# First feed-forward gate of a two-layer transformer block: three narrow matmuls a tile become two

## The chip, the cores and the metric

The kernel runs on one core of one Trainium2 chip. The metric is the device time of one execution in microseconds (us). Three runs of the kernel before gave 350.19, 350.59 and 351.41 us, a median of 350.59 us.

## The reference, cut to what matters

The model has two layers, each of them cross attention and a feed-forward part with a layer norm ahead of either. The change is about the gate of the first feed-forward part, which is a mixture of experts whose experts share one pair of weights:

```
x = x + tanh(g_xattn[0]) * cross_attention_0(layernorm(x), ctx)
x = x + tanh(g_ffn[0])   * ffn_0(layernorm(x), Wg, w1, w2)
x = x + tanh(g_xattn[1]) * cross_attention_1(layernorm(x), ctx, mask)
x = x + tanh(g_ffn[1])   * ffn_1(layernorm(x), Wg, bias, W1, W2, W3, Ws1, Ws2, Ws3)

ffn_0:  logits = xs @ Wg            # (tokens, 128) @ (128, 8)
        gates  = softmax(logits); the two largest of a token are taken,
        out    = (g1 + g2) / max(g1 + g2, eps) * (relu(xs @ w1) @ w2)
```

x holds 4 x 512 tokens of 128 numbers. Since all experts share w1 and w2, what the first gate does to the output is one factor a token. ffn_1 has eight experts of its own and a gate of 8 columns too; its logits are made from the transposed side. All is float32.

## The kernel before, in words

The 2048 tokens are cut into 4 units (u) of 512 tokens, each of 4 tiles (k) of 128 tokens. Five engines run hand-written streams of instructions that meet only at semaphores; each engine takes its stream in order, so the order in the code is the order of the queue.

A product of float32 matrices is split: an operand is a high part (rounded to the f32r type of the TensorE) and a low part (what was lost), and `product` (lines 1022 to 1027) adds three matmuls in PSUM: high times high (L1025), a mixed one (L1026), the other mixed one (L1027). `xth` and `xtl` hold the transposed tokens as high and low part, `ff0h` and `ff0l` the weights of the first feed-forward part: 512 columns of w1, 512 of w2 (from W20), 8 of the first gate (WG0) and 128 of the second gate (WG1), of which 120 are zeros that pad it to a full bank.

Stages: setup and attention 0 (to about 42 us), feed-forward 0 (42 to 82 us), attention 1 (82 to 130 us), feed-forward 1 with its experts (130 us to the end; the middle three rounds are a hardware loop). In attention 0 GpSimd (POOL) runs `attention(0)`: a multiply (L394) and a subtraction (L399) of 128x512 a step, between them `inverse_std` (L369) and, in steps 4 to 7, the four parts of `split_low_0` (L376) that make the low part of the weights, cut as `PLAIN0` says. ScalarE rounds the high parts (L463, L464).

Feed-forward 0 is a loop over g = 4u + c, c being one of 4 chunks of the hidden size. In unit u the TensorE queue holds: at c = 0 `transpose_x(u + 5)` (L1041; the tokens of the next unit), `gate_logits(u)` (lines 1194 to 1203: `product` for each of 4 tiles, so 12 matmuls of 8 columns into the PSUM bank AUX), and for u of 1 or more `transpose_back(u - 1)` (L1053); then for each c `down0(g)` (L1190 to L1192) and `up0(g + 3)` (L1025 to L1027, 512 columns); `make_g1` (L1213) after c = 1; `make_vw1` (L1219) after c = 3. `up0` of a new unit waits for `xt_lo`, the low part of that unit's tokens.

The VectorE queue holds, for each g, `act_lo` (L928), and around it: at c = 1 `top_two(u, 0)` (lines 747 to 758: scale the logits L751, `max` a tile L755, copy the largest L757, subtract it L758); at c = 2 `weighted_residual(u - 1)` (L778), `transposed_low(u + 5)` (L794, which releases `xt_lo`), and `top_two(u, 1)` (L762 to L764); at c = 3 `top_two(u, 2)` and `(u, 3)` (L766 to L772). Inside `top_two` a helper `link` lets VectorE wait for its own last result; `gate_step` counts these steps, TOP_STEPS = 9 a unit, and `gate_logits(u)` waits for 9u of them before it overwrites AUX. ScalarE makes the exponentials (L626) between `top_two` 0 and 1.

The second gate is made by `gate_logits_t` (lines 1341 to 1345): the weights are stationary, 128 columns with the padding, the tokens move, 512 columns. It runs once in the tail of attention 1 and three times in the expert loop.

Of the kernel before, what the change touches and what calls it, by code (L numbers as in the profile page):

```python
# [35 lines left out]
UNITS, TILES = 4, 16  # L36
PER_UNIT = TILES // UNITS
# [4 lines left out]
DFF0 = 512  # L42
CH0 = DFF0 // ROWS
EXPERTS = 8
# [17 lines left out]
W20 = DFF0  # L62
WG0 = W20 + CH0 * D
WG1 = WG0 + EXPERTS
FF0COLS = WG1 + ROWS
PLAIN0 = ((W20, W20 + 172), (W20 + 172, W20 + 344), (W20 + 344, WG0), (WG1, FF0COLS))
LNS = 3 * UNITS
EPS = 1e-5
F32_EPS = 1.1920928955078125e-07
# [3 lines left out]
def flamingo_kernel(nc, x, ctx_wk0, wv0, wq0t, wo0, wkv1, square_w, small, bout, mask, ff0, ew,  # L73
                    gate_scratch, out):
    f32, f32r, bf16 = mybir.dt.float32, mybir.dt.float32r, mybir.dt.bfloat16
    ALU, ACT, AX = mybir.AluOpType, mybir.ActivationFunctionType, mybir.AxisListType

    ctx = ExitStack()
    with ctx:
        def sb(name, shape, dt=f32):  # L80
            return ctx.enter_context(nc.sbuf_tensor(name, shape, dt))

        def sem(name):
            return ctx.enter_context(nc.semaphore(name))
# [6 lines left out]
        ff0h = sb("ff0h", [ROWS, FF0COLS], f32r)  # L91
        ff0l = sb("ff0l", [ROWS, FF0COLS], f32r)
# [3 lines left out]
        xth = sb("xt_hi", [ROWS, UNITS * UTOK], f32r)  # L96
        xtl = sb("xt_lo", [ROWS, UNITS * UTOK], f32r)
# [16 lines left out]
                                    for n in (6, 7, 8, 9))  # L114
# [6 lines left out]
        raw = [ew_raw[:, 0], ew_raw[:, 1]] + [arena[:, 6 * UTOK + n * PER_LOAD * CCOLS:6 * UTOK + (n + 1) * PER_LOAD * CCOLS]  # L121
                                              for n in range(3)]
# [6 lines left out]
                 for t in (v[:, 0:2].rearrange("p b n -> p (b n)"), v[:, 2:4].rearrange("p b n -> p (b n)"))]  # L129
# [23 lines left out]
        rs = sb("rs", [ROWS, LNS + 1, PER_UNIT])  # L153
# [19 lines left out]
        XT, AUX, OT, OB = BANK[0], BANK[1], BANK[6], BANK[7]  # L173


        fl, fs = (AUX[:, n * PER_UNIT * EXPERTS:(n + 1) * PER_UNIT * EXPERTS].rearrange("p (k e) -> p k e", k=PER_UNIT)
                  for n in (1, 2))
        f4 = AUX[:, 3 * PER_UNIT * EXPERTS:3 * PER_UNIT * EXPERTS + 4 * PER_UNIT].rearrange("p (i k) -> p i k", i=4)


        def gate_scratch_at(n):
            return XT[:, n * PER_UNIT * EXPERTS:(n + 1) * PER_UNIT * EXPERTS].rearrange("p (k e) -> p k e", k=PER_UNIT)

        lg, lt, lp = (gate_scratch_at(n) for n in range(3))
        l4 = XT[:, 3 * PER_UNIT * EXPERTS:3 * PER_UNIT * EXPERTS + 2 * PER_UNIT].rearrange("p (i k) -> p i k", i=2)


        in_k0, in_wq0, in_wo0, in_wv0 = sem("in_k0"), sem("in_wq0"), sem("in_wo0"), sem("in_wv0")
# [3 lines left out]
        raw_rounded, raw_split = sem("raw_rounded"), sem("raw_split")  # L192
# [28 lines left out]
        gate_ps, gate_sb, gate_step = sem("gate_ps"), sem("gate_sb"), sem("gate_step")  # L221
        glT_ps, glT_sb, gl_ps, chain = sem("glT_ps"), sem("glT_sb"), sem("gl_ps"), sem("gate_chain")
# [32 lines left out]
        TAIL_GATES = {17: (0, 1, 2), 18: (3, 4, 5, 6, 7)}  # L255

        LN_AT, C_AT = 10, 3
        TOP_STEPS = 9

        HBANK = BANK[2:5]  # L260

# [92 lines left out]
        def _(pool):  # L354
# [17 lines left out]
            def split_low_0(part):  # L372
                w = slice(*PLAIN0[part])
                if part == 0:
                    pool.wait_ge(raw_rounded, 1)
                last = nc.gpsimd.tensor_tensor(ff0l[:, w], raw[0][:, w], ff0h[:, w].bitcast(f32), ALU.subtract)  # L376
                if part == 3:
                    last.then_inc(raw_split, 1)
# [76 lines left out]
        def _(act_e):  # L455
# [4 lines left out]
            def round_high(n):  # L460
                act_e.wait_ge(in_ew[n], 16)
                if n == 0:
                    nc.scalar.activation(ff0h[:, W20:WG0], raw[0][:, W20:WG0], ACT.Copy)  # L463
                    nc.scalar.activation(ff0h[:, WG1:], raw[0][:, WG1:FF0COLS], ACT.Copy).then_inc(raw_rounded, 1)  # L464
                else:
                    nc.scalar.activation(ewh[:, (n - 1) * PER_LOAD:n * PER_LOAD, :],
                                         raw[RAW_OF[n]][:, 0:PER_LOAD * CCOLS].rearrange("p (c n) -> p c n", c=PER_LOAD),
                                         ACT.Copy).then_inc(raw_rounded, 1)
# [213 lines left out]
        def _(dve):  # L682
            count = [0]

            def link(ins):

                count[0] += 1
                ins.then_inc(gate_step, 1)
                dve.wait_ge(gate_step, count[0])
# [47 lines left out]
            def centred_low(part):  # L737
                dve.wait_ge(w1_hi, part + 1)
                w = slice(0, DFF0) if part == 0 else slice(WG0, WG0 + EXPERTS)
                nc.vector.tensor_tensor(ff0l[:, w], AUX[:, 0:DFF0 if part == 0 else EXPERTS], ff0h[:, w].bitcast(f32),  # L740
                                        ALU.subtract).then_inc(w1_lo, 1)

            def spread(col, n=EXPERTS):
                return col.to_broadcast([ROWS, PER_UNIT, n])


            def top_two(u, part):
                if part == 0:
                    dve.wait_ge(gate_ps, u + 1)
                    dve.wait_ge(ln_inv, UNITS + u + 1)  # L750
                    nc.vector.tensor_tensor(fl, AUX[:, 0:PER_UNIT * EXPERTS].rearrange("p (k e) -> p k e", k=PER_UNIT),  # L751
                                            spread(rs[:, UNITS + u, :, None]), ALU.mult).then_inc(gate_sb, 1)
                    dve.wait_ge(gate_sb, u + 1)
                    for k in range(PER_UNIT):
                        last = nc.vector.max(fs[:, k, :], fl[:, k, :])  # L755
                    link(last)
                    link(nc.vector.tensor_copy(g4[:, 0, :], fs[:, :, 0]))  # L757
                    nc.vector.tensor_tensor(gq[:], fs, spread(g4[:, 0, :, None]), ALU.subtract).then_inc(gate_sub, 1)  # L758
                if part == 1:

                    dve.wait_ge(gate_exped, u + 1)
                    nc.vector.reduce_sum(f4[:, 1, :], ge[:, :, 0:2], AX.X)  # L762
                    link(nc.vector.reduce_sum(f4[:, 0, :], ge[:], AX.X))
                    link(nc.vector.reciprocal(g4[:, 2, :], f4[:, 0, :]))  # L764
                if part == 2:
                    link(nc.vector.tensor_tensor(f4[:, 2, :], f4[:, 1, :], g4[:, 2, :], ALU.mult))  # L766
                    link(nc.vector.tensor_scalar(f4[:, 3, :], f4[:, 2, :], F32_EPS, None, ALU.max))
                if part == 3:
                    link(nc.vector.reciprocal(g4[:, 5, :], f4[:, 3, :]))
                    link(nc.vector.scalar_tensor_tensor(f4[:, 0, :], f4[:, 2, :], tg[:, 2:3], g4[:, 5, :],  # L770
                                                        ALU.mult, ALU.mult))
                    link(nc.vector.tensor_tensor(w0[:, u % 2, :], f4[:, 0, :], rs[:, UNITS + u, :], ALU.mult))  # L772
# [134 lines left out]
            for n in range(2):  # L907
                dve.wait_ge(g_hi[0], n + 1)
                v = GL[0][:].rearrange("p b (h i j) -> p b h i j", h=4, i=2)[:, :, :, n, :]
                w = GH[0][:].bitcast(f32).rearrange("p b (h i j) -> p b h i j", h=4, i=2)[:, :, :, n, :]  # L910
# [110 lines left out]
        def _(pe):  # L1021
            def product(out_, hi_lo, moving):

                (h, l), (mh, ml) = hi_lo, moving
                nc.tensor.matmul(out_, h, mh, start=True, stop=False)  # L1025
                nc.tensor.matmul(out_, h, ml, start=False, stop=False)  # L1026
                return nc.tensor.matmul(out_, l, mh, start=False, stop=True)  # L1027
# [102 lines left out]
            for h in range(HEADS[0]):  # L1130
                rows = slice(h % 2 * 64, h % 2 * 64 + 64)
                last = nc.tensor.matmul(BANK[6 + h % 2][:, (h // 2) * ROWS:(h // 2 + 1) * ROWS],
                                        wq0_sb[rows, h // 2, :], kT0[rows, h // 2, :], start=True, stop=True)
            last.then_inc(g_ps[0], 1)
            pe.wait_ge(in_kv1, 16)
            for n in range(2):
                last = nc.tensor.matmul(BANK[3][:, n * ROWS:(n + 1) * ROWS], wkv1_sb[:, n, :], ctx_sb, start=True,
                                        stop=True)
# [55 lines left out]
            def gate_logits(u):  # L1194

                if u >= 1:
                    pe.wait_ge(gate_step, u * TOP_STEPS)
                w = slice(WG0, WG0 + EXPERTS)
                for k in range(PER_UNIT):
                    tok = slice(u * UTOK + k * ROWS, u * UTOK + (k + 1) * ROWS)  # L1200
                    last = product(AUX[:, k * EXPERTS:(k + 1) * EXPERTS], (xth[:, tok], xtl[:, tok]),
                                   (ff0h[:, w], ff0l[:, w]))
                last.then_inc(gate_ps, 1)


# [43 lines left out]
            for g in range(UNITS * CH0):  # L1249
                u, c = divmod(g, CH0)  # L1250
# [5 lines left out]
                last = down0(g)  # L1256
# [82 lines left out]


            def gate_logits_t(n, bank):
                w = slice(WG1, FF0COLS)
                xs = bass.ds(n * UTOK, UTOK)
                pe.wait_ge(xt_lo, n + (3 * UNITS + 1))
                product(bank[:], (ff0h[:, w], ff0l[:, w]), (xth[:, xs], xtl[:, xs])).then_inc(glT_ps, 1)

            def gate_logits_back(n):
                for k in range(PER_UNIT):
# [115 lines left out]
```

## Time and profile before

| what | value |
|---|---|
| median of 3 runs | 350.59 us (350.19 to 351.41) |
| profiled execution, its own time | 347.99 us |
| span of that execution, first to last instruction | 345.7 us |
| TensorE busy | 321.1 us, 93% |
| VectorE busy | 245.2 us, 71% |
| GpSimd busy | 213.7 us, 62% |
| ScalarE busy | 207.9 us, 60% |

The profile's times are microseconds from the span's start unless marked ns. PE is TensorE's matmul, PEld its weight load, DVE VectorE, ACT ScalarE, POOL GpSimd. A matmul's duration in the trace is longer than the step to the next one, since matmuls overlap in the array: what a matmul costs a busy queue is the distance from its start to the next start. The same holds, by a few hundredths of a microsecond, for VectorE.

### The profile page before, as it was taken

The page shows a single profiled execution, that of the slowest core. Times are in us where ns is not written, and L with a number is a line of the kernel's source. Part 1 is how long each engine was busy: PE and PEld are TensorE (multiplying, and loading weights), DVE is VectorE, ACT ScalarE, POOL GpSimd, SP SyncE. Part 2 cuts the span into 40 slices and gives each one's busy share as a digit, 9 for nine tenths or more (in the row PEclk, how much of TensorE's full clock was granted, in tenths as well). Part 3 has the DMA queues.
Part 4 walks back from the last instruction along what each step waited for, and adds up shares of the span by engine and source line. Part 5 has one row for each costly group of instructions (what it writes and reads, how often), then busy time and mean ns, then how long its engine had stood idle before and what let it go on. Part 6 is the DMA issues. An engine that isn't in the chain of part 4 may idle for free.

```text
span 345.7 us, 5436 instructions
## 1 busy us (share of the span) xinstructions
PE 321.1 (93%) x1700; PEld 259.9 (75%) x1700; DVE 245.2 (71%) x633; ACT 207.9 (60%) x373; POOL 213.7 (62%) x186
## 2 busy tenths in 40 slices
PE   4979789998799988999999999999999999999994
PEld 4668667786688986887787887777888777888872
DVE  3889697767889775666876765877666777656663
ACT  2587665664677864765555675555575555655561
POOL 3399679875898933755653655544665554665660
PEclk9999999999999999999999999999999999999999
DMA  7400264000000006200016000007000008100000
GB/s 236 172 1 3 73 239 160 11 2 0 0 2 1 2 1 195 91 0 1 2 66 219 30 0 0 0 20 259 36 0 0 0 2 265 48 2 2 0 2 30
DMA packets 8791, 18.76 MB, mean 54 GB/s; under 512 B 1123, under 2 KB 1348, under 8 KB 8772
## 3 DMA queue, kind: packets, MB, share of 16 engines
q1 hardware_dynamic: 8484, 18.00, 15.4%
q10 hardware_dynamic: 288, 0.52, 0.4%
q8 instruction: 10, 0.16, 0.2%
q14 instruction: 9, 0.07, 0.1%
HBM read 17.40 MB, written 1.11 MB: 54 GB/s over the span
## 4 chain that ended last, share of the span: by engine, by line
PE 46%; DVE 18%; issue 17%; POOL 12%; ACT 4%; DMA 2%; POOLq 1%; DVEq 0%; ACTq 0%
POOL arena L442 8%; PE bank L1025 7%; PE bank L1027 7%; PE bank L1026 7%; PE bank L1309 4%; PE bank L1311 3%; PE bank L1310 3%; PE bank L1107 2%; DVE ssum L812 2%; POOL arena L394 2%; DVE bank L899 2%; DVE smax L804 2%; PE bank L1091 1%; DVE xt_lo L794 1%; DVE act_lo L928 1%
## 5 line engine op out<-in xcount | busy, mean ns | idle before, releaser
L899 DVE TENSOR_TENSOR bank<-arena,bank 128x512 f32<-128x512 f32 x96 | 66.6, 694 | 63.4 <-POOL arena L442 62.6
L575 ACT ACTIVATE arena<-bank 128x512 f32<-128x512 f32 x96 | 57.4, 598 | 59.7 <-PE bank L1027 59.3
L442 POOL TENSOR_TENSOR arena<-arena 128x512 f32<-128x512 f32 (+1 forms) x48 | 62.0, 1293 | 46.4 <-ACT arena L575 46.4
L1025 PE MATMUL bank<-xt_hi,ewh 128*128 (+1 forms) x192 | 76.3, 398 | 0.0
L1027 PE MATMUL bank<-xt_hi,ewl 128*128 (+1 forms) x192 | 75.4, 393 | 0.0
L1026 PE MATMUL bank<-xt_lo,ewh 128*128 (+1 forms) x192 | 74.8, 390 | 0.0
L636 ACT ACTIVATE act_hi<-bank 128x512 fp32r<-128x512 f32 x96 | 57.5, 598 | 20.0 <-DVE bank L899 15.3
L1004 DVE TENSOR_TENSOR act_lo<-bank,act_hi 128x512 fp32r<-128x512 f32 x96 | 65.6, 684 | 0.4
L1309 PE MATMUL bank<-act_hi,ewh 128*128 128x512 f32 x96 | 39.5, 411 | 3.6 <-DVE act_lo L1004 3.6
L1027 PEld LDWEIGHTS bank<-xt_hi,ewl 128*128 128x128 f32 x192 | 36.0, 188 | 8.1
L1026 PEld LDWEIGHTS bank<-xt_lo,ewh 128*128 128x128 f32 x192 | 36.1, 188 | 7.7
L1025 PEld LDWEIGHTS bank<-xt_hi,ewh 128*128 128x128 f32 x192 | 36.1, 188 | 7.3
L442 POOL TENSOR_TENSOR arena<-arena,g_hi 128x512 f32<-128x512 f32 x16 | 20.7, 1296 | 30.3 <-ACT arena L575 21.0
L1311 PE MATMUL bank<-act_hi,ewl 128*128 128x512 f32 x96 | 37.7, 393 | 0.0
L1310 PE MATMUL bank<-act_lo,ewh 128*128 128x512 f32 x96 | 37.5, 390 | 0.0
L399 POOL TENSOR_TENSOR arena<-arena,smax 128x512 f32<-128x512 f32 x24 | 25.2, 1048 | 11.9 <-DVE smax L804 11.7
L442 POOL TENSOR_TENSOR arena<-arena,g_lo 128x512 f32<-128x512 f32 x16 | 20.8, 1299 | 11.7 <-ACT arena L575 11.7
L1309 PEld LDWEIGHTS bank<-act_hi,ewh 128*128 128x128 f32 x96 | 18.0, 188 | 12.2 <-DVE act_lo L1004 9.2
L394 POOL TENSOR_TENSOR arena<-arena,srec 128x512 f32<-128x512 f32 x24 | 25.1, 1048 | 1.2 <-DVE srec L817 1.2
L1107 PE MATMUL bank<-vw,arena 128*128 128x128 f32 x192 | 25.4, 275 | 0.0
L1107 PEld LDWEIGHTS bank<-vw,arena 128*128 128x128 f32 x192 | 23.4, 192 | 0.1
L1091 PE MATMUL bank<-square_sb,arena 128*128 128x128 f32 x96 | 15.0, 278 | 6.9 <-POOL arena L394 6.9
(167 smaller groups left out, 564.7 us busy)
## 6 DMA issues: line engine op xcount, KB each, us to landing
arena<-gate_scratch SPq DMA_DIRECT2D x16, 256.0 KB, 5.9
ew_raw<-ew_dram SPq DMA_DIRECT2D x4, 576.0 KB, 4.1
arena<-ew_dram SPq DMA_DIRECT2D x4, 576.0 KB, 4.4
g_hi<-gate_scratch SPq DMA_DIRECT2D x8, 256.0 KB, 3.5
g_lo<-gate_scratch SPq DMA_DIRECT2D x8, 256.0 KB, 4.3
vw<-gate_scratch SPq DMA_DIRECT2D x4, 256.0 KB, 5.2
out_dram<-X SPq DMA_DIRECT2D x4, 256.0 KB, 2.1
X<-x_dram SPq DMA_DIRECT2D x3, 256.0 KB, 4.9
```

What stands on the lines that cost most here:

```text
L442: nc.gpsimd.tensor_tensor(silu[0:rows, r, :], silu[0:rows, r, :], wb[n][0:rows, :], ALU.mult).then_inc(silu_gated, 1)
L575: nc.scalar.activation(silu[:, j % 3, :], hbank(j)[:], ACT.Silu).then_inc(silu_done, 1)
L636: nc.scalar.activation(acth[:, j % 3, :], vbank(j)[:], ACT.Copy).then_inc(act_hi, 1)
L899: nc.vector.tensor_tensor(vbank(j)[:], silu[:, j % 3, :], vbank(j)[:], ALU.mult).then_inc(act_done, 1)
L1004: nc.vector.tensor_tensor(actl[:, j % 3, :], vbank(j)[:], acth[:, j % 3, :].bitcast(f32), ALU.subtract).then_inc(act_lo, 1)
L1025: nc.tensor.matmul(out_, h, mh, start=True, stop=False)
L1026: nc.tensor.matmul(out_, h, ml, start=False, stop=False)
L1027: return nc.tensor.matmul(out_, l, mh, start=False, stop=True)
L1107: last = nc.tensor.matmul(o, PT[t % 8][:, n * nch + c, :], VW[i][:, u * nch + c, :], start=(c == 0), stop=(c == nch - 1))
L1309: nc.tensor.matmul(OT[:], ewh[:, c, w], acth[:, r, :], start=(c == 0), stop=False)
L1310: nc.tensor.matmul(OT[:], ewh[:, c, w], actl[:, r, :], start=False, stop=False)
L1311: last = nc.tensor.matmul(OT[:], ewl[:, c, w], acth[:, r, :], start=False, stop=(c == NG - 1))
```

## The change

Feed-forward 0's gate: the low part of the 8 gate columns is no longer kept in `ff0l` but in `ff0h`, 16 columns behind the high part, so that one view with two blocks of 8 columns (`wg0_pair`) covers both. A tile's logits are then made by one matmul of the high tokens with all 16 columns and one of the low tokens with the 8 high columns, which adds to the first half. VectorE sums the two halves with a `reduce_sum` over a view of 4 tiles x 8 experts x 2 halves, which goes ahead of the scaling in `top_two(u, 0)` with a `link` of its own, so TOP_STEPS becomes 10. The scratch views in AUX move up, since the logits now take 64 columns.

The place of the low part is taken from the padding of the second gate. So the second gate's weights are no longer padded: the rounding on ScalarE (L464) and the last part of the split on GpSimd (L376) handle 8 columns in place of 128, and `gate_logits_t` has 8 stationary columns and writes 8 rows of its bank in place of 128.

```diff
+WG1_END = WG1 + EXPERTS
+WG0L = WG0 + 2 * EXPERTS
+PLAIN0 = ((W20, W20 + 172), (W20 + 172, W20 + 344), (W20 + 344, WG0), (WG1, WG1_END))
...
+        logit_pairs = AUX[:, 0:2 * PER_UNIT * EXPERTS]
+        wg0_pair = ff0h[:, WG0:WG0 + 4 * EXPERTS].rearrange("p (a b) -> p a b", a=2)[:, :, 0:EXPERTS]
...
-        TOP_STEPS = 9
+        TOP_STEPS = 10
...
-                    nc.scalar.activation(ff0h[:, WG1:], raw[0][:, WG1:FF0COLS], ACT.Copy).then_inc(raw_rounded, 1)
+                    nc.scalar.activation(ff0h[:, WG1:WG1_END], raw[0][:, WG1:WG1_END], ACT.Copy).then_inc(raw_rounded, 1)
...
+                low = ff0l[:, w] if part == 0 else ff0h[:, WG0L:WG0L + EXPERTS]
+                nc.vector.tensor_tensor(low, AUX[:, 0:DFF0 if part == 0 else EXPERTS], ff0h[:, w].bitcast(f32),
...
-                    nc.vector.tensor_tensor(fl, AUX[:, 0:PER_UNIT * EXPERTS].rearrange("p (k e) -> p k e", k=PER_UNIT),
-                                            spread(rs[:, UNITS + u, :, None]), ALU.mult).then_inc(gate_sb, 1)
+                    link(nc.vector.reduce_sum(fl, logit_pairs.rearrange("p (k a e) -> p k e a", k=PER_UNIT, a=2), AX.X))
+                    nc.vector.tensor_tensor(fl, fl, spread(rs[:, UNITS + u, :, None]), ALU.mult).then_inc(gate_sb, 1)
...
-                    last = product(AUX[:, k * EXPERTS:(k + 1) * EXPERTS], (xth[:, tok], xtl[:, tok]),
-                                   (ff0h[:, w], ff0l[:, w]))
+                    both = logit_pairs[:, 2 * k * EXPERTS:2 * (k + 1) * EXPERTS]
+                    nc.tensor.matmul(both.rearrange("p (a e) -> p a e", a=2), xth[:, tok], wg0_pair, start=True, stop=False)
+                    last = nc.tensor.matmul(both[:, 0:EXPERTS], xtl[:, tok], ff0h[:, WG0:WG0 + EXPERTS], start=False,
+                                            stop=True)
...
-                w = slice(WG1, FF0COLS)
+                w = slice(WG1, WG1_END)
-                product(bank[:], (ff0h[:, w], ff0l[:, w]), (xth[:, xs], xtl[:, xs])).then_inc(glT_ps, 1)
+                product(bank[0:EXPERTS, :], (ff0h[:, w], ff0l[:, w]), (xth[:, xs], xtl[:, xs])).then_inc(glT_ps, 1)
```

## Rows read from the trace of the kernel before

**Rows 1.** Windows by stage: span; busy us (count) of PE, PEld, DVE, ACT, POOL; PEclk; DMA.

```profile
15.00:42.00 27.00, 22.28 (x195) 19.39 (x194) 21.71 (x69) 21.15 (x45) 23.24 (x26) 1.00 0.07 23
42.00:82.00 40.00, 37.30 (x201) 29.10 (x201) 31.45 (x133) 22.60 (x38) 32.11 (x19) 1.00 0.26 90
...
142.00:195.00 53.00, 52.52 (x235) 41.90 (x234) 37.60 (x82) 31.66 (x57) 29.27 (x23) 1.00 0.15 52
```

**Rows 2.** Chain that ended last, in unit 1: start us, us, what.

```profile
55.05 0.21 DVE bank L751
55.28 0.41 DVE bank L755 x4
...
57.74 0.61 DVE xt_lo L794
58.39 0.50 PE bank L1025
```

**Rows 3.** Who waited for whom, 42 to 82 us: us in total, times, longest us.

```profile
DVE bank L751 <- PE bank L1027: 6.8, 3, 2.3
```

**Rows 4.** PE's timeline, unit 1: first gate matmul, and the instruction after the twelfth.

```profile
53.53 0.25 PE L1025 MATMUL bank<-ff0h,xt_hi 128*128 128x8 f32 x1
...
54.87 0.65 PE L1053 MATMUL bank<-square_sb,oT 128*128 128x128 f32 x4
```

**Rows 5.** DVE's timeline, unit 0: `act_lo` and L751, with no idle time before it.

```profile
44.78 0.68 DVE L928 SCALAR_TENSOR_TENSOR act_lo<-bank,act_hi 128x512 fp32r<-128x512 f32 x1
45.38 0.19 DVE L751 TENSOR_TENSOR bank<-bank,rs 128x32 f32<-128x32 f32 x1
```

**Rows 6.** PE's timeline: unit 0's last gate matmul, and its waits for VectorE.

```profile
44.21 0.25 PE L1027 MATMUL bank<-ff0h,xt_lo 128*128 128x8 f32 x1
...
47.68 0.50 PE L1025 MATMUL bank<-xt_hi,ff0h 128*128 128x512 f32 x1 [0.87 <-DVE xt_lo L794]
...
69.09 0.50 PE L1025 MATMUL bank<-xt_hi,ff0h 128*128 128x512 f32 x1 [0.76 <-DVE xt_lo L794]
...
80.91 0.50 PE L1190 MATMUL bank<-act_hi,ff0h 128*128 128x512 f32 x1 [0.31 <-DVE act_lo L928]
```

**Rows 7.** DVE's timeline: the reduction L763 and the instruction that waits for it.

```profile
58.31 0.19 DVE L763 TENSOR_REDUCE bank<-ge 128x4 f32<-128x32 f32 x1
58.54 0.18 DVE L764 RECIPROCAL g<-bank 128x4 f32<-128x4 f32 x1
```

**Rows 8.** Groups by line and form (busy us, mean ns of one | idle before): DVE's long reduction.

```profile
L812 DVE TENSOR_REDUCE ssum<-arena 128x16 f32<-128x512 f32 x16 | 10.9, 681 | 3.4 <-ACT arena L541 3.3
```

**Rows 9.** The chain from 35.4 to 38 us.

```profile
35.45 0.42 POOL ff0l L376
35.88 1.02 POOL arena L394
...
36.94 0.66 PE bank L1091 x4
```

**Rows 10.** Groups by line and form: POOL's short instructions.

```profile
L376 POOL TENSOR_TENSOR ff0l<-ew_raw,ff0h 128x172 fp32r<-128x172 f32 x2 | 1.1, 545 | 0.0
...
L376 POOL TENSOR_TENSOR ff0l<-ew_raw,ff0h 128x128 fp32r<-128x128 f32 x1 | 0.5, 453 | 0.0
...
L362 POOL CAST mask_b<-X 128x128 fp32r<-128x128 f32 x1 | 0.3, 293 | 0.0
```

**Rows 11.** Groups by line and form: ACT's short copies in attention 0.

```profile
L464 ACT ACTIVATE ff0h<-ew_raw 128x128 fp32r<-128x128 f32 x1 | 0.3, 298 | 0.0
L482 ACT ACTIVATE ff0h<-bank 128x8 fp32r<-128x8 f32 x1 | 0.2, 168 | 0.0
```

**Rows 12.** PE's timeline in the expert loop: second gate's first matmul, and the fourth from it.

```profile
157.08 0.40 PE L1025 MATMUL bank<-xt_hi,ff0h 128*128 x1
...
157.78 0.39 PE L1025 MATMUL bank<-xt_hi,ewh 128*128 x1
```

**Rows 13.** Weight loads of 8 columns (ns min/median/max) and of 128 (mean ns).

```profile
L1356 PEld LDWEIGHTS bank<-square_sb,gw x16: 84/86/89, 128.4 to 280.6; 128*8 128x8 f32 x16
...
L1091 PEld LDWEIGHTS bank<-square_sb,arena 128*128 128x128 f32 x64 | 7.6, 140 | 5.3 <-POOL arena L394 2.2 <-ACT vw L590 1.6
```

More of the change, by code:

```diff
@@ L65 @@
 FF0COLS = WG1 + ROWS
-PLAIN0 = ((W20, W20 + 172), (W20 + 172, W20 + 344), (W20 + 344, WG0), (WG1, FF0COLS))
+WG1_END = WG1 + EXPERTS
+WG0L = WG0 + 2 * EXPERTS
+PLAIN0 = ((W20, W20 + 172), (W20 + 172, W20 + 344), (W20 + 344, WG0), (WG1, WG1_END))
+assert WG0L == WG1_END
 LNS = 3 * UNITS
@@ L176, in flamingo_kernel @@
         fl, fs = (AUX[:, n * PER_UNIT * EXPERTS:(n + 1) * PER_UNIT * EXPERTS].rearrange("p (k e) -> p k e", k=PER_UNIT)
-                  for n in (1, 2))
-        f4 = AUX[:, 3 * PER_UNIT * EXPERTS:3 * PER_UNIT * EXPERTS + 4 * PER_UNIT].rearrange("p (i k) -> p i k", i=4)
+                  for n in (2, 3))
+        f4 = AUX[:, 4 * PER_UNIT * EXPERTS:4 * PER_UNIT * EXPERTS + 4 * PER_UNIT].rearrange("p (i k) -> p i k", i=4)
         def gate_scratch_at(n):
@@ L739, in centred_low @@
                 w = slice(0, DFF0) if part == 0 else slice(WG0, WG0 + EXPERTS)
-                nc.vector.tensor_tensor(ff0l[:, w], AUX[:, 0:DFF0 if part == 0 else EXPERTS], ff0h[:, w].bitcast(f32),
+                low = ff0l[:, w] if part == 0 else ff0h[:, WG0L:WG0L + EXPERTS]
+                nc.vector.tensor_tensor(low, AUX[:, 0:DFF0 if part == 0 else EXPERTS], ff0h[:, w].bitcast(f32),
                                         ALU.subtract).then_inc(w1_lo, 1)
@@ L1197, in gate_logits @@
                     pe.wait_ge(gate_step, u * TOP_STEPS)
-                w = slice(WG0, WG0 + EXPERTS)
                 for k in range(PER_UNIT):
                     tok = slice(u * UTOK + k * ROWS, u * UTOK + (k + 1) * ROWS)
-                    last = product(AUX[:, k * EXPERTS:(k + 1) * EXPERTS], (xth[:, tok], xtl[:, tok]),
-                                   (ff0h[:, w], ff0l[:, w]))
+                    both = logit_pairs[:, 2 * k * EXPERTS:2 * (k + 1) * EXPERTS]
+                    nc.tensor.matmul(both.rearrange("p (a e) -> p a e", a=2), xth[:, tok], wg0_pair, start=True, stop=False)
+                    last = nc.tensor.matmul(both[:, 0:EXPERTS], xtl[:, tok], ff0h[:, WG0:WG0 + EXPERTS], start=False,
+                                            stop=True)
                 last.then_inc(gate_ps, 1)
```

## The prediction

> **What bounds the kernel now.** I first read the busy shares by stage, to see where TensorE is the bound. In the expert loop it is busy 52.52 of 53 us; in feed-forward 0, where the changed matmuls are, 37.30 of 40 us, and no other engine is full there (VectorE 31.45, GpSimd 32.11) [rows 1]. So feed-forward 0 is not bound by one engine: they hand the work to each other, and a saving counts only where it lies on that path. The granted clock is 1.00 in every stage [rows 1].
>
> Next the chain that ended last. In unit 1 it runs through the gate itself: the last gate matmul releases VectorE's scaling L751 at 55.05, VectorE then works without a gap through L755, L757, L758, `act_lo`, the residual L778 and `xt_lo` (L794), and that releases TensorE's `up0` at 58.39 [rows 2]. TensorE then works without a gap to the next unit's gate. Both waits of this circle are in the rows: VectorE waited 3 times for the gate matmuls, 6.8 us in all [rows 3], and TensorE waits for `xt_lo` at 47.68 and 69.09, and in the last unit for the `act_lo` that follows it, at 80.91 [rows 6]. One round takes 69.09 - 58.39 = 10.70 us [rows 2, 6]. In units 1, 2 and 3 the gate matmuls are on the path, and so is all that VectorE does between them and `xt_lo`.
>
> Unit 0 differs. Its last gate matmul starts at 44.21 [rows 6] and VectorE reaches L751 only at 45.38, since it is still at earlier work [rows 5]. There the gate matmuls have a cover of 45.38 - 44.21 - 0.25 = 0.9 us and are off the path, while VectorE is on it: TensorE's `up0` at 47.68 waits 0.87 us for its `xt_lo` [rows 6].
>
> The third place is earlier. At the end of attention 0 the chain lies on GpSimd: the last part of the weight split L376 takes 0.42 us of it, then comes the multiply L394, for which TensorE's transposes L1091 wait [rows 9]. The L376 of this row is the one with 128 columns.
>
> **The change part by part.**
>
> Gate matmuls taken away: 4 of 12 a unit. From the first start to the next instruction's start the 12 take 54.87 - 53.53 = 1.34 us, 0.112 us each [rows 4]; four less are 0.446 us. On the path three times: -1.34 us. In unit 0 they are hidden behind VectorE's queue and give nothing; were that cover gone, they would be worth another 0.45. Width is not what costs at this size: the 8-column ones step by 0.112 us, and four transposes that move 128 columns each hold only 0.66 us of the chain, the fill of the array included [rows 9]. So a matmul of 16 columns is taken at the price of one of 8.
>
> The Trainium skill, "TensorE: Matmul & The Clock Gate", section "Back-to-back issue gap", speaks against the change: a stream of weight loads and matmuls of 128 columns goes at about 81 ns each, so that the three units would give back 12 x 0.081 = 0.97 in place of 1.34 us, and the whole sum would be -0.17 us (an estimate from the page). The trace has 0.112 us, and the sum goes by the trace.
>
> The reduction added on VectorE, once a unit. No row shows one of 128x32 out of 128x64 in PSUM. The nearest are L763, 32 elements in 0.19 us [rows 7], and L812, 512 elements in 0.68 us [rows 8]: 0.49 / 480 = 1.0 ns an element, so 64 elements are 0.19 + 0.03 = 0.22 us. To that comes what `link` costs: L764, which waits for L763, starts 0.23 us after it, 0.04 more than its duration [rows 7]. So 0.26 us a unit. The bounds are 0.19, L763's duration with nothing for the link, and 0.60, the step of a 512-element reduction (0.68 less the overlap of 0.08 with which L751 follows an instruction of 0.68 [rows 5]), if 32 short sums of strided elements cost as much. I take 0.26, since L763 is nearest in size. It is on the path in all four units, in unit 0 too: +1.04 us. Behind it on VectorE are queued L751 to L758, `act_lo`, L778 and `xt_lo`; for them wait ScalarE's exponential L626 and TensorE's `up0`.
>
> What is late next: in units 1 to 3 TensorE arrives 0.45 us earlier at its wait and VectorE's release comes 0.45 - 0.26 = 0.19 us earlier, so the wait of 0.76 us grows to about 1.0. In unit 0 TensorE arrives 0.45 earlier and `xt_lo` 0.26 later. VectorE's idle time before L751, 2.3 us a unit [rows 3], is far longer than 0.45, so no other work of its own stands in the way; L772, the last of the TOP_STEPS for which the next gate's matmuls wait, lies ahead of that idle time.
>
> GpSimd's split of 8 columns in place of 128 is on the path [rows 9]. 172 columns take 545 ns, 128 take 453, so 2.1 ns a column, and 8 columns come to 453 - 250 = about 200 ns [rows 10]. It saves the difference, 0.25, of which I take 0.24 since its share of the chain is 0.42 and not 0.45. Bounds: 0.13, if 8 columns cost no less than the cast's 293 ns [rows 10], and 0.35, if hardly anything is left. It counts once: -0.24 us.
>
> ScalarE's rounding of 8 columns in place of 128: 298 ns against 168 for a copy of 8 columns [rows 11]. In this stage ScalarE has 21.15 busy of 27 us and GpSimd 23.24 [rows 1], and the steps behind it hang on GpSimd; I take nothing. Without that cover it would be 0.13 us.
>
> `gate_logits_t` with 8 stationary columns: 512 columns move as before, three matmuls from 157.08 to 157.78, 0.233 us each [rows 12]. What a narrower load saves lies beside the matmul before it, so I take nothing; the case in which it counts is a rival. Fewer rows of a bank are written; ScalarE has always read only 8. The low part of the first gate goes to another place at the same cost.
>
> The sum: 4 x 0.26 - 3 x 0.446 - 0.24 = 1.04 - 1.34 - 0.24 = -0.54 us. The span of 345.7 becomes 345.2 and the profiled execution's 347.99 becomes 347.45; the median of the runs, 350.59, is 2.60 above that execution, so I expect a median of 350.05 us. All later stages wait for what comes before them, so the half microsecond goes through to the end.
>
> **The rivals.**
>
> The reduction is dear. Its place is VectorE ahead of L751, four times on the path; its output is 32 short sums over elements 8 apart in PSUM, a form that no row shows. The kernel is slower than before from a step of (1.34 + 0.24) / 4 = 0.395 us on. At the bound of 0.60 us the sum is 2.40 - 1.58 = +0.82 us, so 351.4; over 0.3% slower (1.05 us) it is from 0.66 us on. For it speaks only that the form is new; against it that reductions of 8 and of 32 elements a result differ by 1 ns an element alone [rows 7, 8]. Chance 0.10, most of it within 0.3%.
>
> The narrow stationary operand shortens the loop. The loop is full on TensorE [rows 1], and a load of 8 columns takes 86 ns against 140 for one of 128 [rows 13]. If these loads were not hidden, 12 of them (three in the tail, nine in the loop) would save 12 x 0.054 = 0.65 us, and the sum would be -1.19, so 349.4. Against it: 0.233 us for 512 columns [rows 12] is twice what a pair of load and short matmul needs [rows 4], so the load isn't the bound. Chance 0.08.
>
> The Trainium skill, "TensorE: Matmul & The Clock Gate", section "LDWEIGHTS (loading the stationary operand)", has the load's time go with its columns, 128 at about 107 ns and so 8 at about 7; by that the same case would save 12 x 0.1 = 1.2 us (an estimate from the page). The rows show a fall too, by 54 ns.
>
> The change doesn't do what it says: the moving operand in two blocks is not taken at the price of 8 columns. If the wide matmuls stepped by 0.233 us, as 512 columns do, the twelve on the path would cost 12 x 0.121 = 1.45 more, a sum of +0.91, so 351.5. Nothing speaks for it but that two blocks are new. Chance 0.03.
>
> The cut on GpSimd gives nothing, because L394 then waits for something else, such as VectorE's reciprocal. The sum is then -0.30, so 350.3. Against it: GpSimd is the busiest engine of the stage [rows 1], and the chain passes from L376 to L394 without a wait [rows 9]. Chance 0.09, all within 0.3%.
>
> **How the numbers follow.** The forecast of 350.05 has 0.70. The three runs of before spread over 1.2 us, so a median of few can be off by some 0.4 us, and 0.3% (1.05 us) is about what a measurement of this kernel can tell from no change. Faster by over 0.3% (below 349.54): the narrow operand's 0.08 and the forecast's edge with scatter, together 0.15. Slower by over 0.3% (above 351.64): the dear reduction and the dear matmul with scatter, together 0.07. Within 0.3%: 0.78. The range from 349.4 to 351.0 takes in the narrow operand at its low end and a reduction of about 0.5 us at its high end.
>
> **What would show it.** In the changed kernel: the 8 gate matmuls of a unit in about 0.89 us; the reduction at about 0.22 us and the scaling 0.26 us behind it; TensorE's wait for `xt_lo` near 1.0 us in units 1 and 2; one round in 10.5 us in place of 10.7; the last L376 near 0.2 us and L394 that much earlier; the second gate's three matmuls still 0.70 us, and the loop's rounds as long as before. The prediction is wrong if the reduction's step is above 0.4 us, if the wide matmuls step by over 0.15 us, or if the loop's rounds change.

## The result and the profile after

The changed kernel takes 348.71 us (median of 20 runs), beside 349.77 for 20 runs of the kernel before. The two medians are 1.06 us apart, a ratio of 0.9970. The ratio that goes with the interval is 0.9954, worked out from the single runs and not from the medians, with a 95% interval of 0.9934 to 0.9973: faster by 0.46%, about 1.6 us, where 0.54 us was forecast. The median of 348.71 lies below the range of 349.4 to 351.0. The direction was right and the size was not.

The profiled execution of the changed kernel takes 348.83 us with a span of 346.4, longer than the 345.7 of the one before. So it isn't the place to look for a gain of 1.6 us; it is the place to check the sum, stage by stage.

The chain of the changed kernel in unit 1 and at the end of feed-forward 0 (start us, us, what), to be read beside rows 2 and the last of rows 6:

```profile
54.60 0.24 DVE bank L759
...
58.21 0.50 PE bank L1033
...
80.37 0.50 PE bank L1198
```

L1198 is the counterpart of L1190: 80.37 in place of 80.91. The setup, whose length varies with its transfers, ended at the same time in both executions (ScalarE's first scores, L521, start at 18.17 and 18.16), so up to here the change has brought 0.54 us, the forecast sum. Its terms, in the timelines of TensorE, VectorE and GpSimd (start us, us, engine line op; idle time before it):

```profile
53.53 0.26 PE L1209 MATMUL bank<-ff0h,xt_hi 128*128 128x16 f32 x1
...
54.43 0.66 PE L1061 MATMUL bank<-square_sb,oT 128*128 128x128 f32 x4
```

```profile
54.60 0.23 DVE L759 TENSOR_REDUCE bank<-bank 128x32 f32<-128x64 f32 x1 [1.01 <-PE bank L1210]
54.87 0.20 DVE L760 TENSOR_TENSOR bank<-bank,rs 128x32 f32<-128x32 f32 x1
```

```profile
35.41 0.20 POOL L383 TENSOR_TENSOR ff0l<-ew_raw,ff0h 128x8 fp32r<-128x8 f32 x1
```

The eight gate matmuls take 54.43 - 53.53 = 0.90 us (forecast 0.89); the reduction's step is 0.27 (forecast 0.26); GpSimd's split is 0.20 us long (forecast 0.20). And TensorE's wait for GpSimd behind that split (the place of rows 9), first in the kernel before, then in the changed one:

```profile
36.94 0.66 PE L1091 MATMUL bank<-square_sb,arena 128*128 128x128 f32 x4 [2.00 <-POOL arena L394]
...
36.67 0.66 PE L1099 MATMUL bank<-square_sb,arena 128*128 128x128 f32 x4 [1.75 <-POOL arena L401]
```

L1099 is L1091's counterpart. TensorE's idle time before it, 2.00 us in the kernel before, is now 1.75. That number turns out to be the point.

What the profiled execution lost again came after 90 us. Windows of it, ahead of and in that stretch (busy us and count of PE, PEld, DVE, ACT, POOL; granted clock; DMA):

```profile
90.00:91.00 1.00, 0.76 (x3) 0.66 (x4) 1.00 (x5) 1.00 (x2) 0.90 (x1) 1.00 0.00 0
...
91.00:94.00 3.00, 3.00 (x14) 2.76 (x14) 2.48 (x6) 1.76 (x4) 2.11 (x3) 0.51 0.00 0
94.00:96.00 2.00, 2.00 (x14) 1.78 (x13) 1.39 (x6) 0.35 (x2) 1.96 (x2) 0.88 0.00 0
```

From 91 us to somewhat after 94 the granted clock is half, 1.2 GHz in place of 2.4. The profiled execution of the kernel before has 1.00 throughout. The last transposes of the gate weights ahead of the expert loop start at 129.13 us here and at 128.55 there: 0.54 us gained and 1.1 lost.

The mean granted clock of each run is known, and it sorts the times. One of the 20 runs, 354.17 us, is of a slower kind that several kernels here show in a run or a few, some at a mean clock of 1.000; such runs are left out of all groups and ratios. The other 19 of the changed kernel: 8 at 0.997 to 1.000 with 347.26 to 347.99 us, and 11 at 0.995 with 348.68 to 349.13. A mean of 0.997 to 0.999 need not mean a stretch at half clock in the work: in the one such execution that was profiled (0.997, with the gaps filled, below) the clock falls only behind TensorE's last matmul. So 0.997 to 1.000 is counted as full clock here.

### The profile page after: what moved, and what is told of

It is laid out like the page before. It is cut to its first block, busy times and chain, and to the rows that moved or that the text cites. A ratio compares the mean times of both kernels' runs of the same rounds, so it can differ in the third digit from the quotient of the medians.

```text
span 346.4 us, 5408 instructions
## 1 busy us (share of the span) xinstructions
PE 321.2 (93%) x1684; PEld 258.9 (75%) x1684; DVE 247.0 (71%) x637; ACT 207.7 (60%) x373; POOL 213.4 (62%) x186
## 3 DMA queue, kind: packets, MB, share of 16 engines
HBM read 17.40 MB, written 1.11 MB: 53 GB/s over the span
## 4 chain that ended last, share of the span: by engine, by line
PE 47%; issue 17%; DVE 16%; POOL 13%; ACT 4%; DMA 2%; POOLq 1%; DVEq 0%; ACTq 0%
POOL arena L449 8%; PE bank L1033 7%; PE bank L1035 7%; PE bank L1034 7%; PE bank L1318 4%; PE bank L1320 3%; PE bank L1319 3%; PE bank L1115 3%; POOL arena L401 2%; DVE ssum L820 2%; DVE bank L907 2%; PE bank L1099 2%; DVE act_lo L936 1%; PE bank L1228 1%; POOL arena L406 1%
## 5 line engine op out<-in xcount | busy, mean ns | idle before, releaser
L1115 PE MATMUL bank<-vw,arena 128*128 128x128 f32 x192 | 26.2, 281 | 0.0
L1115 PEld LDWEIGHTS bank<-vw,arena 128*128 128x128 f32 x192 | 24.3, 198 | 0.1
L812 DVE TENSOR_REDUCE smax<-arena 128x16 f32<-128x512 f32 x24 | 16.3, 680 | 7.5 <-ACT arena L532 4.9
```

The lines of the kernel that those rows point to most:

```text
L1115: last = nc.tensor.matmul(o, PT[t % 8][:, n * nch + c, :], VW[i][:, u * nch + c, :], start=(c == 0), stop=(c == nch - 1))
```

## The experiments

There were two theories to begin with. **Theory A**: the work goes as the sum has it, and the rest is TensorE's clock, which falls to half in some executions and more often in the kernel before. **Theory B**: what helps is somewhere else, a wait that full-clock executions show too, or the shorter matmul stream of feed-forward 0. Ratios are to the kernel before on the same chip; the kernel before ran anew beside each set.

### The kernel before, again

No edit.

> The kernel before, unchanged, to see what its 350 and 351 us runs are. Theory A (TensorE's clock): its times fall into groups that go with the mean granted clock: about 348.0 us at 1.000, about 349.2 at 0.995 (one stretch at half clock, as the changed kernel shows after 91 us), and the 351.3 group at a still lower mean clock, 0.99 or less. Theory B (another wait, for instance a transfer): the 351.3 group has the same clock as the 349.2 or the 348.0 group.

With its clocks known, the kernel before has three groups. Over the runs beside the three sets of experiments:

| mean granted clock | runs | us |
|---|---|---|
| 1.000 | 27 | 347.72 to 348.47 |
| 0.995 | 41 | 349.02 to 350.34 |
| 0.990 | 16 | 350.91 to 351.57 |

This kernel's own runs of the set fall into the same groups (2, 6 and 3 runs). Their ratio to the same kernel beside them is 1.0022 (0.9993 to 1.0052), which shows how far chance alone moves a ratio of 12 runs. The profiled execution, of the middle group, shows a stretch that the rows above don't have. Windows, columns as above, and TensorE's timeline:

```profile
34.00:37.00 3.00, 1.00 (x9) 0.81 (x8) 2.93 (x9) 1.11 (x2) 2.89 (x5) 0.98 0.09 17
37.00:40.00 3.00, 3.00 (x14) 2.90 (x15) 1.25 (x9) 1.65 (x2) 1.80 (x2) 0.50 0.47 180
40.00:42.00 2.00, 2.00 (x16) 1.82 (x15) 0.45 (x1) 0.82 (x2) 0.68 (x1) 0.93 0.00 0
```

```profile
36.84 1.11 PE L1091 MATMUL bank<-square_sb,arena 128*128 128x128 f32 x4 [2.00 <-POOL arena L394]
```

In the three microseconds to 37 TensorE was busy for one; then it runs at 0.50, 1.2 GHz, until somewhat after 40. The four transposes behind the gap take 1.11 us in place of 0.66. This execution's span is 347.2 where the full-clock one has 345.7: this stretch costs 1.5 us, the one after 91 us about 1.1. The full-clock execution is just as idle ahead of the same gap (busy 1.00 us from 34 to 37) and keeps 1.00 behind it. A run with two such stretches would have a mean clock of 0.990, which is how I read that group; no execution of it was profiled for this kernel. Theory A's first part holds as far as the groups go: the 350 and 351 us runs go with a lower mean clock.

### Only the second gate unpadded

```diff
-PLAIN0 = (..., (WG1, FF0COLS))
+PLAIN0 = (..., (WG1, WG1 + EXPERTS))
...
-                w = slice(WG1, FF0COLS)
+                w = slice(WG1, WG1 + EXPERTS)
```

ScalarE's rounding is cut in the same way; the first gate keeps its three matmuls.

> Only the second gate's weights are unpadded (8 columns in place of 128 in ScalarE's rounding, GpSimd's last split and the stationary operand); the first gate stays at three matmuls a tile. By my sum: -0.24 us at full clock, so 347.75 against 347.99, with L394 after the last split 0.24 us earlier and feed-forward 0's rounds still 10.70 us. Theory A: the groups of before stay, the 351 us group included, as TensorE's work in 42 to 82 us is unchanged. Rival (the unpadding is what helps): the 351 us group is gone and the ratio to before is 0.996 or less.

Measured: median 348.63 us, ratio 0.9983 (0.9958 to 1.0009); 6 runs at 0.999 or 1.000 with 347.73 to 348.50 us, 6 at 0.995 with 348.76 to 349.36, none at 0.990. The 351 us group is absent from these 12 runs although feed-forward 0 is untouched, against what I had written under Theory A (that the group would stay) and for its rival. The ratio itself is too wide to decide. The gap before L1091 is 1.75 us here as well, which gave Theory A its present form: it is that gap.

### Only the first gate changed

```diff
-WG0L = WG0 + 2 * EXPERTS
+WG0L = FF0COLS
...
-        ff0h = sb("ff0h", [ROWS, FF0COLS], f32r)
+        ff0h = sb("ff0h", [ROWS, WG0 + 2 * (WG0L - WG0)], f32r)
```

The second gate keeps its padding; the low part lies behind it, and the tile is 136 columns larger.

> Only the first gate is changed (two matmuls a tile, the sum on VectorE); the second gate keeps its 128 padded columns, with the low part of the first gate behind them. By my sum: 4 x 0.26 - 3 x 0.446 = -0.30 us at full clock, so 347.69. Theory A: if what the clock loses hangs on the timing in feed-forward 0, the 351 us group is gone here and the ratio to before is 0.996 or less. Rival: the groups of before stay and the ratio is 0.999.

Measured: 351.88 us, ratio 1.0062 (1.0034 to 1.0089). Neither of the two expected: slower, and slower at any clock (350.35 us at 0.997). One round of the expert loop, which holds nothing of the change, takes 53.94 us in place of 53.30. The profiled execution (mean clock 0.987) also shows both stretches at half clock in one execution, which no trace of a kernel with its tiles in place does:

```profile
38.20:41.40 3.20, 3.20 (x14) 2.80 (x14) 1.00 (x4) 1.45 (x2) 1.06 (x2) 0.51 0.27 108
93.00:96.00 3.00, 3.00 (x13) 2.60 (x12) 2.62 (x7) 1.75 (x4) 2.01 (x3) 0.50 0.00 0
```

It has the fall behind the last matmul as well; together that makes 0.987, and without it the two stretches make 0.990. The edit had changed more than it was meant to: all tiles behind `ff0h` lie 544 bytes further in each partition. That the addresses are the cause is Theory C. So the first gate was tried again without moving anything, and the move by itself.

### Only the first gate changed, nothing moved

```diff
-WG0 = W20 + CH0 * D
-WG1 = WG0 + EXPERTS
+WG1 = W20 + CH0 * D
+WG1_END = WG1 + ROWS
+WG0 = WG1_END
+WG0L = WG0 + EXPERTS
...
+        ff0h = sb("ff0h", [ROWS, FF0COLS + EXPERTS], f32r)
+        ff0l = sb("ff0l", [ROWS, FF0COLS - EXPERTS], f32r)
```

The weights' columns are reordered to match. Only `ff0l` starts elsewhere, 32 bytes further; all tiles behind it stay.

> Only the first gate is changed, as in e3, but with the second gate's padded columns ahead of the first gate's in the weights, so that no tile behind them moves in memory. Theory A (what helped beyond my sum is that GpSimd's short split makes TensorE's gap before L1091, 2.00 us, shorter, and the clock then no longer falls behind it): the gap here is 2.00 us as before, so the group at clock 0.990 is still there, and the full-clock runs lie at -0.30 us, 347.6 against 347.9; ratio to before 0.998 to 1.000. Rival B (the fewer and later matmuls of feed-forward 0 are what keeps the clock up): no run at 0.990, ratio 0.996. Theory C on e3 (its loss was the moved addresses): the loop's rounds are back at 53.3 us from 53.9.

Measured: 349.90 us, ratio 1.0018 (0.9994 to 1.0043). 1 run at 1.000 with 347.51 us, 6 at 0.995, 5 at 0.990 with 350.59 to 351.07. The gap before L1091's counterpart is 2.00 us, and the group at 0.990 is there. The profiled execution is at full clock: its `down0(15)` starts at 80.49, 62.49 us after its first scores (18.00), where the kernel before has 80.91 - 18.17 = 62.74: 0.25 us gained, with 0.30 expected. The two matmuls a tile, which give the change its name, do what the sum says and bring no gain that the measurement tells from none. They don't keep the clock up either, which is against the second half of Theory B. The loop's rounds are back at 53.3.

### Only GpSimd's last split shorter

```diff
-PLAIN0 = (..., (WG1, FF0COLS))
+PLAIN0 = (..., (WG1, WG1 + EXPERTS))
...
             nc.gpsimd.tensor_copy(mask_b[:], mask_z).then_inc(consts, 1)
+            nc.gpsimd.tensor_copy(ff0l[:, WG1 + EXPERTS:FF0COLS], pad[:, 0:ROWS - EXPERTS])
```

> The kernel before with one edit: GpSimd's last split has 8 columns, and the zeros of its padding are written once at the start, where GpSimd is idle. ScalarE's rounding, the gates' matmuls and the 128 stationary columns stay. Theory A: gap before L1091 1.76 us, no run at clock 0.990, full-clock runs at -0.24 us (347.7), ratio 0.996 to 0.998. Rival B: the 0.990 group stays (5 in 28 of before) and the ratio is 0.999.

Measured: 348.04 us, ratio 0.9961 (0.9939 to 0.9983). 11 of 12 runs at 0.997 to 1.000 with 347.60 to 348.23 us, one at 0.995, none at 0.990. TensorE's timeline of the profiled execution:

```profile
36.48 0.66 PE L1092 MATMUL bank<-square_sb,arena 128*128 128x128 f32 x4 [1.75 <-POOL arena L395]
```

0.24 us of GpSimd's work taken away makes the kernel 0.39% faster, 1.4 us by the ratio. This one edit has as much of the gain as the interval can tell from the whole change. Part of the 1.4 us may be that the stretch after 91 us shows in 1 run of 12 (the profiled one), where the kernel with the second gate unpadded, with the same gap of 1.75 us, has it in 6 of 12; whether that is the edit or chance was not tested.

### Work in the gap, and more work in all

```diff
+                        if i == 0 and t == 6:
+                            pe.wait_ge(w1_lo, 2)
+                            for _ in range(2):
+                                nc.tensor.matmul(AUX[:, 0:384], ident, square_sb[:, 0:384], start=True, stop=True)
                         pe.wait_ge(p_norm[i], t + 1)
```

> The kernel before, with two matmuls of 384 float32 columns that nobody reads in TensorE's queue ahead of the wait for L394, to fill 1.3 of the 2.0 us gap before L1091. They do work that the program before doesn't need. Theory A: no run at clock 0.990, since the stretch at half clock after 36.9 us (1.5 us dearer) is gone; the runs at 0.995 that remain are those with the half-clock stretch after 91 us, at +1.1 us; ratio 0.996 to 0.998 although TensorE has more to do. If the clock had nothing to do with the gap: groups as before, ratio 1.000 or above.

Measured: 348.77 us, ratio 0.9975 (0.9952 to 0.9998). 7 runs at 0.998 to 1.000 with 347.88 to 348.89 us, 5 at 0.995 with 349.10 to 349.64, none at 0.990. The idle time before L1091 is 0.70 us, L394 ends no earlier, and the work is more by two matmuls that nobody reads; the kernel is faster, if by little more than the interval allows. No shorter path can explain that. The runs at 0.995 lie 0.9 us above the others by their means (forecast 1.1), and the profiled one shows the stretch after 91 us.

### The gap back in the changed kernel

```diff
                 if part == 3:
                     last.then_inc(raw_split, 1)
+                    nc.gpsimd.tensor_copy(ff0l[:, WG1_END:FF0COLS], pad[:, 0:ROWS - EXPERTS])
```

> The changed kernel with one GpSimd copy of 120 columns behind the short split, which nobody needs, so that L394's counterpart comes about 0.25 us later and TensorE's gap is 2.0 us again. By my sum: +0.25 us at full clock. Theory A: the group at clock 0.990 is back (a fifth to a third of the runs), the runs at 0.995 now hold some at +1.5 us (349.2 to 349.9), and the median rises by 1 us or more, to 349.5 or so; ratio to before 0.999. Rival: only +0.25 us and no run at 0.990, ratio 0.996.

Measured: 349.44 us, ratio 1.001 (0.9981 to 1.0038). 1 run at 1.000 (347.68 us), 7 at 0.994 or 0.995 (348.66 to 349.77), 3 at 0.990 (350.49 to 350.93). TensorE's timeline and a window of the profiled execution, columns as above:

```profile
37.13 1.07 PE L1100 MATMUL bank<-square_sb,arena 128*128 128x128 f32 x4 [1.98 <-POOL arena L402]
```

```profile
37.00:40.00 3.00, 2.87 (x13) 2.87 (x14) 1.31 (x10) 1.65 (x2) 2.09 (x3) 0.54 0.47 178
```

This puts a quarter of a microsecond back on GpSimd, and the changed kernel's gain is gone: the group at 0.990 is back, and so is the stretch at half clock behind the gap.

### Both kernels with the gaps filled

Both got the two matmuls of above, one of 384 columns ahead of L1091 at 89 us and one of 192 ahead of L1072 at 90 us:

```diff
+                        if i == 1 and t == 0:
+                            pe.wait_ge(gate_step, UNITS * TOP_STEPS)
+                            nc.tensor.matmul(AUX[:, 0:384], ident, square_sb[:, 0:384], start=True, stop=True)
                         pe.wait_ge(p_norm[i], t + 1)
...
+                            if i == 1 and s == UNIT_STEPS[1]:
+                                nc.tensor.matmul(AUX[:, 0:192], ident, square_sb[:, 0:192], start=True, stop=True)
                             pe.wait_ge(xt_lo, 2 * i * UNITS + u + 1)
```

> The kernel before with the same unread matmuls in TensorE's three gaps (36, 89 and 90 us) as the busy version of the changed kernel. Theory A: with the clock kept up in both, what is left between them is the work alone. All runs at clock 0.997 or above, 347.9 to 348.5 us, a median near 348.3, which is 0.54 above the busy changed kernel's 347.8; ratio to before 0.996 to 0.997. If the difference of the two kernels were anything but the clock and my sum, the gap between the two busy kernels would be over 1 us.

> The changed kernel with matmuls that nobody reads in three of TensorE's gaps: before L1091 at 36.7 us (two of 384 columns), before L1091's counterpart at 89.0 us (one of 384) and before L1072's counterpart at 90.2 us (one of 192). Theory A: every run at clock 1.000, all within 347.3 to 347.9 us, ratio to before about 0.995, and to the changed kernel's median of 348.71 some 0.997. If the half-clock stretch after 91 us doesn't hang on the gaps before it, the group at 0.995 stays with its 11 of 20 runs.

Measured: the kernel before so filled 348.16 us, ratio 0.9968 (0.9946 to 0.9990), 11 runs at 0.997 to 1.000 with 347.89 to 348.56 us. The changed kernel so filled 347.80 us, ratio 0.9949 (0.9923 to 0.9974), 11 runs at 0.997 to 1.000 with 347.37 to 348.12. Not one of these 22 runs is at 0.995. And of the 23 runs of the kernel before with its first gap filled, here and above, none is at 0.990, where 16 of its 84 runs without are. What is left between the two is 0.36 us by their medians (they ran in different sets, on different chips) and 62.73 - 62.23 = 0.50 us by their traces, from the first scores to `down0(15)`; counted to the end of the span it is still 0.51. That is the forecast's sum but for 0.04. The filled stretch of the changed kernel around 90 us:

```profile
90.00:96.00 6.00, 5.68 (x40) 4.95 (x40) 5.44 (x16) 4.71 (x9) 5.01 (x6) 1.00 0.00 0
```

The changed kernel with its gaps filled has the lowest median of all kernels here. It was not timed beside the changed kernel itself; against 348.71 its 347.80 would be 0.26% less.

### Tiles moved, nothing else

```diff
-        ff0h = sb("ff0h", [ROWS, FF0COLS], f32r)
+        ff0h = sb("ff0h", [ROWS, FF0COLS + 136], f32r)
```

> The kernel before with 136 unused columns (544 bytes a partition) added to the tile ff0h, so that all tiles behind it lie elsewhere, as in e3; no instruction changes. Theory C (e3's loss was the addresses): the expert loop's round, 53.3 us before, becomes 53.9, and the whole 2 to 2.6 us longer than before at the same clock, 350.3 at 0.997 or above. If e3's loss came from its matmuls: rounds of 53.3 and the times of before.

Measured: 353.56 us (4 runs), ratio 1.0129 (1.0082 to 1.0176). TensorE's timeline, the same transposes in two rounds of the loop:

```profile
175.70 0.60 PE L1356 MATMUL bank<-square_sb,gw 128*8 128x128 f32 x4
...
229.64 0.60 PE L1356 MATMUL bank<-square_sb,gw 128*8 128x128 f32 x4
```

A round takes 229.64 - 175.70 = 53.94 us, as in the kernel that had moved by accident; 53.30 without the move. All its 4 runs are at 0.990 or 0.992, and the profiled one has the stretch after 91 us, so the ratio of 1.0129 holds clock as well as the move; the round is what the move costs by itself. In that round TensorE is busy 53.48 of 53.94 us, 52.81 of 53.30 without the move: the time is added in its matmuls and not in a wait. Theory C holds: what the loop lost is the moved addresses.

## Why the prediction was wrong

**The path through the gate: right.** The gate matmuls on the chain in units 1 to 3 and hidden in unit 0, the reduction on it in all four, GpSimd's split once. The sum of -0.54 us is what the profiled executions show at 80.37 against 80.91.

**Matmuls, reduction, split: right in size.** 0.112 us a matmul, 16 columns for the price of 8; the reduction's step 0.27 for 0.26; the split 0.20 for 0.20. The table of waits of the changed kernel, 42 to 82 us, beside rows 3:

```profile
DVE bank L759 <- PE bank L1210: 4.8, 3, 1.9
```

In units 2 and 3 this wait fell from 2.32 to 1.87 us, the 0.45 of four matmuls. In unit 1 it fell from 2.20 to 1.01, since a small instruction of VectorE's ahead of it (L721) took 1.02 us in place of 0.28; the wait covered that and it cost the path nothing. TensorE's wait for `xt_lo` was to be near 1.0 us in units 1 and 2, and is:

```profile
68.74 0.50 PE L1033 MATMUL bank<-xt_hi,ff0h 128*128 128x512 f32 x1 [1.02 <-DVE xt_lo L802]
```

**The narrow stationary operand: right to give it nothing.** In the groups by line and form the load itself fell from 188 to 89 ns; the three matmuls take 0.69 us (0.70 before) and a round of the loop 53.3 us.

```profile
L1033 PEld LDWEIGHTS bank<-xt_hi,ff0h 128*8 128x8 f32 x4 | 0.4, 89 | 0.1
```

The Trainium skill, "TensorE: Matmul & The Clock Gate", section "LDWEIGHTS (loading the stationary operand)", would have about 7 ns for 8 columns (an estimate from the page's formula); the trace has 89.

**The step that failed is "the median of the runs, 350.59, is 2.60 above that execution, so I expect a median of 350.05 us".** It carried the 2.60 us over as if it were a constant of the measurement. It was time inside the kernel that the profiled execution didn't have: its own time, 347.99, is 2.3 us above its span, and the three runs shown, 350.19 to 351.41, would by the same 2.3 have spans of 347.9 to 349.1 and not 345.7. By their times they belong with the groups of a lower mean clock (their clocks are not on record). I called this scatter of the measurement. The three runs were also a high sample: 20 runs of the kernel before have a median of 349.77, which is 0.82 below 350.59. Of the 1.34 us by which 350.05 misses 348.71, these are 0.82; the other 0.52 is what the change brought between the medians beyond the sum (1.06 in place of 0.54). So over half of the miss is luck of a small sample; but from 349.77 the sum would still have given 349.23, and what lies below that is the clock's part. And "the granted clock is 1.00 in every stage" was true of one execution, one of the third of executions in which it is.

**The term that was missing** is the clock behind the gap. I had TensorE's wait for L394 in rows 9, without its length of 2.00 us, and priced the 0.24 us by which it shortens as 0.24 us. Its price is that, and the half-clock stretch besides. By their mean clocks 41 runs of the kernel before had one stretch and 16 two, of 84; at +1.5 and +3.3 us (the means of the groups) that is 41/84 x 1.5 + 16/84 x 3.3 = 1.4 us a run. The changed kernel has 11 of 19 at +1.1, which is 0.6. The difference is some 0.7 us, and with the work, 0.54, that makes about 1.25 us, or 0.36%, inside the interval of the ratio (0.27 to 0.66%). The 20 runs of before behind the ratio had more of the long times than the 84, 7 of them at 351.2 us or above and 4 below 348.3, which may be chance and would account for a measured gain above this estimate.

**The rivals.** None of the four was it. The dear reduction, the dear wide matmul and the narrow operand are refuted by the rows above; that the cut on GpSimd gives nothing is the opposite of what happened: alone it has a ratio of 0.9961, where the first gate alone has 1.0018. The forecast missed the time because it lacked the clock, not because a rival came true.

**What stays open.** It is open why the gap of 2.00 us is followed by half clock only in part of the executions, and why with one of 1.75 no run was at 0.990 and no profile shows the stretch. The fall was seen in one trace each of the kernel before, the kernel moved by accident and the changed kernel with the gap back; that the runs at 0.990 have it is read from their mean clock. How often the second stretch, after 91 us, occurs also isn't explained: by the mean clock 11 of 19 runs in the changed kernel, 6 of 12 with the second gate unpadded, 1 of 12 with only the split shortened, while the gaps before it are the same 1.2 and 0.6 us in their traces. With these gaps filled it showed in none of 22 runs.

## What to carry to other kernels

When the median of the runs lies above the profiled execution, look for the reason before you carry the difference over: sort the runs by the mean granted clock of TensorE, and take a profile of a slower one. On a chain with several engines, a gap of TensorE's can have two prices, its length and what the clock does behind it, as here 0.25 us and a stretch of 1.5; so ask of each edit elsewhere, however small, whether it makes such a gap shorter or longer. And an experiment that enlarges a tile moves all that lie behind it: keep the addresses, or price the move by itself.

## What the runs showed of the hardware

- A gap of TensorE's of 2.00 us, in a stretch where it was busy for 1.0 of 3 us, was followed in one profiled execution of the kernel before by some 3 us at a granted clock of 0.50, at a cost of 1.5 us, and in another by none. With a gap of 1.75 us at the same place no run had the 0.990 clock, in 43 runs of three kernels.
- Matmuls that nobody reads, 1.3 us of them in a gap of 2.0, made the kernel before faster: ratio 0.9975 (0.9952 to 0.9998).
- Where tiles lie matters: all that stand behind `ff0h` 544 bytes further in each partition and a round of the expert loop, where TensorE is busy 52.5 of 53 us, takes 53.94 us in place of 53.30, with the same instructions. The groups by line and form, of the loop in the kernel before, moved:

```profile
L1310 PE MATMUL bank<-act_lo,ewh 128*128 128x512 f32 x66 | 26.0, 395 | 0.0
```

In the kernel before its mean is 391 ns. The other large groups of the loop rose too, by 1 to 3 ns. Which of the tiles is the one that must not move was not tried.
- A VectorE sum of two elements 8 apart in PSUM, 32 of them a partition, takes 0.23 us; the estimate from the two contiguous reductions of rows 7 and 8 was 0.22.
